# Set-up of a filter stage: factors in parts of 8, 8, 16 and 32 heads, a branch flag of its own, and routing's small operations moved

### What is the reference?

```python
# x: (128, 64, 1024); lengths, adapter ids: (128,); weight: (16, 1024, 1024)
dt = exp(log_dt);  A = -exp(log_A_real) + 1j * A_imag;  dtA = A * dt[:, None]
Ct = (C[..., 0] + 1j * C[..., 1]) * (exp(dtA) - 1.0) / A
K = 2.0 * einsum('hn,hnl->hl', Ct, exp(dtA[:, :, None] * arange(1024))).real   # a filter of 1024 taps per head
y = irfft(rfft(x, 2048) * rfft(K, 2048)[None], 2048)[..., :1024]               # causal convolution
y = (y + x * D[:, None]) * (arange(1024)[None, :] < length[:, None])[:, None, :]
x = x + y
x = x + einsum('bsi,boi->bso', x, weight[adapter_ids])                          # one matrix per batch
```

### What was edited?

Part 0 becomes 8 heads, and parts of 8, 16 and 32 follow; the filters are made in groups of 8, 8, 16, 16 and 16 heads. GpSimd makes the decay products of the first two parts only; VectorE makes those of the last two and all phase products. The flag for the length comes from a matmul of its own beside the first routing matmuls, and both branches wait for it alone. Of the routing's small operations, those up to the picked slots stay in set-up, after the factors of part 1; the rest goes into heads 1 to 3 of the stage, and its matmuls into heads 1 and 3 on TensorE. Two PSUM areas move. Loads of the matrix pieces come some heads later.

```diff
-GROUPS = 4
-GH = H // GROUPS
+PART_AT = (0, 8, 16, 32, H)
+GROUP_AT = (0, 8, 16, 32, 48, H)
+GROUPS = len(GROUP_AT) - 1
...
-        SINES_AT = {3: 0, 4: 1, 5: 2}
-        FILTERS_AT = {8: 1, 9: 2, 10: 3}
-        FIRST_MATRIX_AT = (18, 21, 24, 27)
+        STARTS_AT, TILES_AT = 1, 3
+        FILTERS_AT = {8: 2, 17: 3, 18: 4}
+        STORES_AT = {10: 2, 20: 3, 21: 4}
+        LAST_PIECE_AT = 24
+        FIRST_MATRIX_AT = (23, 26, 29, 32)
         SECOND_MATRIX_AT = (42, 46, 50)
-        LATE_LOADS = 28
+        LATE_LOADS = 30
...
# GpSimd
-            for hs in (FIRST, OTHERS):
+            def decay_rates(hs):
...
                 nc.gpsimd.tensor_tensor(big[5][:, hs, :], rate, sa, ALU.mult).then_inc(decays, 1)
                 nc.gpsimd.tensor_tensor(big[6][:, hs, :], rate, sb, ALU.mult).then_inc(decays, 1)
-                if hs == OTHERS:
-
-                    nc.gpsimd.tensor_tensor(big[0][:, hs, :], turns, sa, ALU.mult).then_inc(phases, 1)
-                    nc.gpsimd.tensor_tensor(big[4][:, hs, :], turns, sb, ALU.mult).then_inc(phases, 1)
-
+
+            pool.wait_ge(pars_ready, 1)
+            decay_rates(PARTS[0])
+
+            pool.wait_ge(e1_ready, 1)
+            decay_rates(PARTS[1])
...
# ScalarE
-            decay(FIRST, 2)
+            decay(PARTS[0], 2)
             for i, g in enumerate(PHASE):
-                sine(FIRST, g, 3 + i)
+                sine(PARTS[0], g, 3 + i)
             copy_filters(0)
-            decay(OTHERS, 4)
+            for i, g in enumerate(PHASE):
+                sine(PARTS[1], g, 6 + i)
+            decay(PARTS[1], 4)
...
+                rows_high(0)
+                copy_filters(1)
                 filter_high(0)
-                rows_high(0)
...
-                    if h in SINES_AT:
-                        sine(OTHERS, PHASE[SINES_AT[h]], 6 + SINES_AT[h])
+                    if h == 5:
+                        sine(PARTS[2], PHASE[0], 9)
+                        sine(PARTS[2], PHASE[1], 10)
+                    if h == 6:
+                        sine(PARTS[2], PHASE[2], 11)
+                        decay(PARTS[2], 6)
...
# VectorE
+            def phase_products(part):
...
+                go(V.tensor_tensor(g[part][4], wide(part, 1), sb, ALU.mult))
+                link(V.tensor_tensor(g[part][0], wide(part, 1), sa, ALU.mult))
+
+            def decay_products(part):
...
+                V.tensor_tensor(g[part][5], wide(part, 0), sa, ALU.mult).then_inc(decays, 1)
+                V.tensor_tensor(g[part][6], wide(part, 0), sb, ALU.mult).then_inc(decays, 1)
...
+            phase_products(0)
+            sine_phase(0)
+            cosine_phase(0)
+            second_phase(0)
 
             dve.wait_ge(routed, 1)
+            V.tensor_scalar(long_flag[0:1, :], long_ps[0:1, :], 1.0, None, ALU.min).then_inc(long_ready, 1)
+            go(V.tensor_copy(ranks[:, :], route_ps))
+            go(V.tensor_copy(cols[0:NA, 13:14], cols_ps[0:NA, :]))
+            scaled_sine(0)
+            scaled_cosine(0)
+            first_factor(0)
+            second_factor(0)
...
+            phase_products(1)
+            sine_phase(1)
+            add_skip(0)
+            cosine_phase(1)
+            second_phase(1)
+            scaled_sine(1)
+            scaled_cosine(1)
+            first_factor(1)
+            second_factor(1)
...
+            rows_low(0)
+            link(V.tensor_scalar(mask, step_row[:, :], len_f[:, 0:1], None, ALU.is_lt))
...
+            def factors(h):
+
+                if h == 3:
+                    phase_products(2)
+                if h == 4:
+                    sine_phase(2)
+                    cosine_phase(2)
+                if h == 5:
+                    second_phase(2)
+                    decay_products(2)
...
+                if h == 16:
+                    second_factor(3)
...
+                    if h == STARTS_AT:
+                        copy_rows()
+                    if h == STARTS_AT + 1:
+                        tile_marks()
+                    if h - 1 in FILTERS_AT:
+                        add_skip(FILTERS_AT[h - 1])
+                    factors(h)
+                    if h == TILES_AT:
+                        make_table()
...
-            dve.wait_ge(table_ready, 1)
-            long_ = dve.value_load(table[0:1, LONG_AT:LONG_AT + 1], min_val=0, max_val=1)
+            dve.wait_ge(long_ready, 1)
+            long_ = dve.value_load(long_flag[0:1, 0:1], min_val=0, max_val=1)
...
# TensorE
-            T.matmul(cols_ps[0:NA, 0:1], member[:, :], ones[:, 0:1], start=True, stop=True).then_inc(routed, 1)
+            T.matmul(cols_ps[0:NA, 0:1], member[:, :], ones[:, 0:1], start=True, stop=True)
+            T.matmul(long_ps[0:1, :], scal[:, 5:6], ones[:, 0:1], start=True, stop=True).then_inc(routed, 1)
...
+                pe.wait_ge(e1_ready, 2)
+                make_filters(1)
                 for h in range(H):
...
+                    if h == 0:
+
+                        pe.wait_ge(k_copied, 2)
+                    if h == STARTS_AT + 1:
+
+                        pe.wait_ge(rows_copied, 1)
+                    if h == TILES_AT + 1:
+
+                        pe.wait_ge(table_ready, 1)
                     if h + 1 < H:
                         turn_head(h + 1)
                     pe.wait_ge(u_low, h + 1)
                     products(h, width, 1, 0)
+                    if h == STARTS_AT:
+                        starts_and_rows()
+                    if h == TILES_AT:
+                        tile_rows()
...
-            pe.wait_ge(table_ready, 1)
-            long_ = pe.value_load(table[0:1, LONG_AT:LONG_AT + 1], min_val=0, max_val=1)
+            pe.wait_ge(long_ready, 1)
+            long_ = pe.value_load(long_flag[0:1, 0:1], min_val=0, max_val=1)
```

More of the change, by code:

```diff
@@ L45 @@
 STEP_AT = 2 * SLOTS
-LONG_AT = STEP_AT + TILES
+TABLE = STEP_AT + TILES
 MAKE = NA
@@ L90, in cond_resid_kernel @@
         len_f = place("len_f", [1], F32)
-        table = place("table", [LONG_AT + 1], I32)
+        table = place("table", [TABLE], I32)
+        long_flag = place("long_flag", [1], I32)
         live = place("live", [L // 4], I32)
@@ L124, in cond_resid_kernel @@
         picked = place("picked", [SLOTS], F32)
-        rows = place("rows", [LONG_AT + 1], F32)
+        rows = place("rows", [TABLE], F32)
+        ranks = place("ranks", [2 * NA], F32)
         d_col = place("d_col", [H], F32)
@@ L146, in cond_resid_kernel @@
         route_ps = prod_ps[:, 0, HALF:HALF + 2 * NA]
-        cols_ps = prod_ps[:, 0, HALF + 2 * NA:HALF + 2 * NA + 2]
-        tiles_ps = prod_ps[:, 0, HALF + 2 * NA + 2:HALF + 2 * NA + 2 + TILES]
-        rows_ps = prod_ps[:, 1, 0:2 * SLOTS + 1]
+        cols_ps = prod_ps[:, 0, HALF + 2 * NA:HALF + 2 * NA + 1]
+        long_ps = prod_ps[:, 0, HALF + 2 * NA + 1:HALF + 2 * NA + 2]
+        starts_ps = turned_ps[:, 1, 0:1]
+        rows_ps = turned_ps[:, 1, HALF:HALF + 2 * SLOTS]
+        tiles_ps = turned_ps[:, 1, 0:TILES]
         def sem(name):
@@ L160, in cond_resid_kernel @@
         decays = sem("decays")
-        phases = sem("phases")
         decays_done = sem("decays_done")
@@ L175, in cond_resid_kernel @@
         routed = sem("routed")
+        long_ready = sem("long_ready")
+        rows_copied = sem("rows_copied")
         tiles_counted = sem("tiles_counted")
@@ L208, in cond_resid_kernel @@
         FREE = BUFS
-        FIRST, OTHERS = slice(0, GH), slice(GH, H)
+        PARTS = [slice(a, b) for a, b in zip(PART_AT, PART_AT[1:])]
         PHASE = (1, 3, 4)
-        SINES_AT = {3: 0, 4: 1, 5: 2}
-        FILTERS_AT = {8: 1, 9: 2, 10: 3}
-        FIRST_MATRIX_AT = (18, 21, 24, 27)
+        STARTS_AT, TILES_AT = 1, 3
[3 more added lines that the diff above has]
+        FIRST_MATRIX_AT = (23, 26, 29, 32)
         SECOND_MATRIX_AT = (42, 46, 50)
-        LATE_LOADS = 28
+        LATE_LOADS = 30
         def g_buf(g):
-            return 0 if g == 0 else [h for h, at_g in FILTERS_AT.items() if at_g == g][0] % BUFS
+            return 1 if g < 2 else [h for h, at_g in FILTERS_AT.items() if at_g == g][0] % BUFS
         block = ctx.enter_context(nc.Block())
@@ L268, in store_filters @@
                     sp.wait_ge(k_ready, g + 1)
-                    sp.dma_start(kpad[GH * g:GH * g + GH, 0:L].rearrange("h (a b) -> a h b", b=RB),
-                                 kmat[0:RA, GH * g:GH * g + GH, :]).then_inc(k_stored[g], 16)
+                    hs = slice(GROUP_AT[g], GROUP_AT[g + 1])
+                    sp.dma_start(kpad[hs, 0:L].rearrange("h (a b) -> a h b", b=RB), kmat[0:RA, hs, :]
+                                 ).then_inc(k_stored[g], 16)
                 store_filters(0)
@@ L277, in _ @@
                     load_strip(h)
+                store_filters(1)
                 quarters = [(0, PIECES - 1, q) for q in range(4)] + [(1, k, q) for k in range(PIECES) for q in range(4)]
                 for h in range(BUFS, H):
[L281 to L287, removed]
+                    if h - 2 in STORES_AT:
```

(163 more changed lines are left out.)

14 lines of the change are left out of this document (4 added, 10 removed).

### What does the profiler show before the change?

One profiled execution on the slowest core, in us unless ns is written; L12 is line 12 of the kernel. 1 busy time (PEld: TensorE's weight loads), 2 busy tenths in 40 slices (PEclk: granted clock), 3 DMA queues, 4 the chain that ended last, 5 costly groups with the idle time before them and its releaser, 6 DMA issues.

```text
span 1328.5 us, 22396 instructions
## 1 busy us (share of the span) xinstructions
PE 1205.8 (91%) x6284; PEld 1054.8 (79%) x6285; DVE 985.6 (74%) x612; ACT 292.0 (22%) x288; POOL 346.3 (26%) x167
## 2 busy tenths in 40 slices
PE   0399999999999969899999989999997996999886
PEld 0299999999999967687878868788886885888775
DVE  7675368833665339999969999877879959959970
ACT  1243333333333311111121111211111121111111
POOL 5233333333333312211222221222221121121220
PEclk9999999999999989999999999999998997999898
DMA  7257787889877749766757766665766656656421
GB/s 193 67 180 223 221 282 245 242 284 280 271 250 234 244 127 223 174 167 165 174 149 175 174 172 160 171 166 140 184 147 150 165 136 159 161 148 158 109 72 42
DMA packets 154823, 238.59 MB, mean 180 GB/s; under 512 B 14098, under 2 KB 112530, under 8 KB 154770
## 3 DMA queue, kind: packets, MB, share of 16 engines
q1 hardware_dynamic: 90866, 134.60, 39.4%
q10 hardware_dynamic: 63904, 103.31, 26.5%
HBM read 170.46 MB, written 70.03 MB: 181 GB/s over the span
## 4 chain that ended last, share of the span: by engine, by line
issue 77%; POOL 14%; DVE 4%; PE 3%; DVEq 1%; POOLq 1%; ACT 0%
POOL t_split L367 6%; POOL u_split L374 6%; PE prod_ps L1035 3%; DVE wt L807 2%; DVE wt L803 1%; DVEq L886 0%; DVE turned L798 0%; POOL big L356 0%; DVEq L867 0%; DVE raw L796 0%; POOL big L355 0%; POOL big L360 0%; POOL big L359 0%; POOLq L363 0%; POOLq L376 0%
## 5 line engine op out<-in xcount | busy, mean ns | idle before, releaser
L1035 PE MATMUL prod_ps<-wt,u_split 128*128 x3312 | 771.9, 395 | 57.2 <-DVE wt L807 40.8
L1035 PEld LDWEIGHTS prod_ps<-wt,u_split 128*128 128x128 f32 x3312 | 632.6, 191 | 196.2 <-issue 63.9
L976 PE MATMUL prod_ps<-t_split,u_split 128*128 128x400 f32 (+7 forms) x2304 | 376.1, 320 | 10.9 <-issue 10.4
L976 PEld LDWEIGHTS prod_ps<-t_split,u_split 128*128 128x128 f32 x2304 | 362.8, 190 | 21.0 <-issue 10.7
L374 POOL TENSOR_TENSOR u_split<-plain,u_split 128x1024 fp32r<-128x1024 f32 x69 | 169.6, 2458 | 651.0 <-ACT u_split L484 651.0
L798 DVE STREAM_TRANSPOSE turned<-raw 128x2048 f32<-128x2048 f32 x64 | 262.5, 4102 | 2.2
L807 DVE TENSOR_TENSOR wt<-turned,wt 128x2048 f32 (+1 forms) x64 | 236.4, 3694 | 9.6 <-DVE wt L803 9.2
L367 POOL TENSOR_TENSOR t_split<-strip,t_split 128x1024 fp32r<-128x1024 f32 x64 | 155.7, 2433 | 286.9 <-ACT t_split L427 286.9
L860 DVE STREAM_TRANSPOSE plain<-xn 128x1024 f32<-128x1024 f32 x69 | 145.7, 2111 | 86.8 <-POOL u_split L374 80.6
L491 ACT COPY res<-prod_ps 128x1024 f32<-128x1024 f32 x69 | 70.1, 1017 | 477.9 <-issue 318.1
L772 DVE TENSOR_TENSOR u_split<-turned_ps,u_split 128x1024 fp32r<-128x1024 f32 x64 | 78.0, 1219 | 123.0 <-ACT u_split L433 123.0
(11 more groups left out here) (157 smaller groups left out, 120.0 us busy)
## 6 DMA issues: line engine op xcount, KB each, us to landing
raw<-in_L_cond_weight_dram SPq DMA_DIRECT2D x256, 256.0 KB, 4.7
xn<-x_dram ACTq DMA_DIRECT2D x138, 256.0 KB, 2.8
out_dram<-res ACTq DMA_DIRECT2D x138, 256.0 KB
x_in<-in_x_dram SPq DMA_DIRECT2D x64, 512.0 KB, 4.7
strip<-kpad_dram SPq DMA_DIRECT2D x64, 512.0 KB, 5.9
x_dram<-x_in ACTq DMA_DIRECT2D x64, 512.0 KB, 6.1
kpad_dram<-kmat SPq DMA_DIRECT2D x4, 64.0 KB, 5.0
c_sb<-in_L_cond_C_dram SPq DMA_DIRECT2D x1, 32.0 KB, 2.2
```

The lines of the kernel that those rows point to most:

```text
L976: ins = T.matmul(acc[:, lo:hi], u[:, lhs, m, :], t[:, rhs, lo - P * m:hi - P * m], start=(m == 0 and (lhs, rhs) == (0, 0)), stop=(P * m + ...
L1035: ins = T.matmul(prod_ps[:, s, HALF * half:HALF * half + HALF], u_split[s][:, lhs, c, :], wt[:, bass.ds(at_buf + at_w, HALF)], start=(c == ...
```

### What were the times without the change?

| what | value |
|---|---|
| time, median of 3 runs | 1329.36 us (1327.49 to 1329.81) |
| profiled execution: its time, its span | 1330.15 us, 1328.5 us |
| TensorE (matmul) busy | 1205.8 us, 91% |
| VectorE busy | 985.6 us, 74% |
| ScalarE busy | 292.0 us, 22% |
| GpSimd busy | 346.3 us, 26% |
| granted TensorE clock, mean | 0.974 |

### What was expected?

TensorE was taken to bound the filter stage; a start about 21 us earlier, less 3 us of routing on TensorE, with VectorE's later products hidden, gives 18 us: 1311.5 us, between 1305 and 1320.

### Did it help?

The kernel now needs 1.2% less time.

The changed kernel takes 1313.03 us (median of four runs, 1311.91 to 1314.02), the kernel before beside it 1329.59 us. The ratio is 0.9879 with a 95% interval of 0.9865 to 0.9893, so 16.6 us are gained. Run once more beside other kernels it took 1312.18 us, a ratio of 0.9877 (0.9861 to 0.9894). The profiled execution took 1312.65 us and has a span of 1310.6 us, 17.9 us less than before.

The account below looks back on a forecast made before the run.

Parts of the forecast that it names:

- 21 us of earlier start: Filter stage: TensorE's first product, at 62.11 us before the change, starts about 21 us earlier.
- 3 us of routing: Routing matmuls move into TensorE's filter stage, the table's taken at 1.49 us, the others the same: 3 us come back.
- TensorE bounds the stage: Filter stage: TensorE busy for all of 100 to 200 us, so an earlier first product moves the end by as much.
- GpSimd's wide products stretched the factor chain by some 10 us: Set-up: beside them a 0.69 us subtraction took 3.14 us, four steps in a row until 36.7, some 10 us lost.
- the table was late because of the factor chain: Set-up: the routing table waits for the factor chain of 16 heads, whose last step starts at 41.49 us.
- strongest way to a slower end: First 16 heads: delayed low parts stall TensorE some 1.5 us each, 24 us; 1335 us, with 0.04 for slower.
- VectorE's later products hide: Filter stage: VectorE has over 4 us free per 6.5 us head, so products of about 1 us per 512 columns hide.
- the second stage only shifts: After the filter stage: an earlier first product moves the end by as much; the sum has no term for the second stage.

Follow-up runs that it names:

- the table first: Changed kernel with only the flag undone: the branch again waits for the routing table, the routing's later operations and matmuls ahead of it; 1324.52 us, ratio 0.9967.

### Why was the prediction right, and where its sum was off?

The forecast was 1311.5 us, from 21 us of earlier start less 3 us of routing; measured were 1313.0. The mechanism held; the sizes of the earlier start and of the routing were off, a wait that the sum put at nothing came up in head 0, and the second stage took longer than before.

**The main cause is that two chains which both ended late were cut at once, so TensorE's first product starts at 38.67 us instead of 62.11.** One chain went from the routing table through the branch; the other from the factors through the strip of head 0. With the early flag alone the first product waited for the strip and started at 53.84 (time down by 4.4 us); with the narrower parts and lighter GpSimd work alone it waited for the table and started at 57.01 (down by 4.7). Only both together gave 38.67 and 16.6 us, or 17.2 in the repeat. The two gains alone add to 9.1 us.

**That TensorE bounds the stage** held: from 101 to 466 us it is busy for 365.00 of 365.00 us. So an earlier start carries through the whole stage.

**That GpSimd's wide products stretched the factor chain by some 10 us** held. With them put back beside the narrower parts, steps that take 0.3 to 0.4 us alone took 0.7 to 2.1 us, the first eight heads' factors ended 10 us later, the first product started at 47.86, and the kernel took 1319.68 us. Each stretched step lasts about as long as a GpSimd product beside it. The Trainium skill says so as a rule ("SBUF — State Buffer", Who interferes with whom): the second port pair is an exclusive lock held for a whole instruction, and the loser blocks; the 1.88 us steps beside products of 1.95 to 2.08 us agree. (Before the change the fourth stretched step ended at 37.2, half a microsecond after the 36.7 that the prediction gives, which is where GpSimd ended.)

**That the table was late because of the factor chain** was only part of it. In the kernel before, two of the table's last steps, of 80 columns, ran beside GpSimd's first strip subtractions (52.18 to 56.85):

```profile
52.28 2.30 DVE L761 TENSOR_SCALAR picked<-iota_f,rt 1x80 f32<-1x80 f32 x1
...
54.70 2.20 DVE L763 TENSOR_SCALAR picked<-picked 1x80 f32<-1x80 f32 x1
```

In the changed kernel the same two steps take 0.25 and 0.19 us, so some 4 us of the table's lateness came from there.

**The start 21 us earlier** was too small: it was 23.4. I had the first factors at 29.5, the second at 38 and the strip's high part at 41; they ended at 28.1, 36.2 and 38.6. I had taken 10 us off the first chain's 20.5 and shortened the rest by a third for half the width, which gives 7.0 us; it takes 6.6. From its start at 21.7 the rule gives 28.7, so the 29.5 that I wrote is 0.8 us later than its own working.

**The 3 us of routing on TensorE** were too much. I took the table's matmuls at the 1.49 us that they had cost in set-up; in the stage the same ten instructions take 0.85 us, right behind other products, and both routing heads together lengthen by 1.7 us.

**Put at nothing was a wait in head 0.** The prediction had it as its strongest way to a slower end: VectorE's later work, held up by GpSimd's strips, delays the low parts and TensorE stalls some 1.5 us in each of the first 16 heads. It came in one head only, and not by the products or the table's marks. TensorE waits 1.44 us for the low part of head 0's rows, and head 0 is 1.75 us longer than before (12.67 us from the first product to the transposition in head 1, against 10.92). The reason stands in VectorE's timeline of the changed kernel, beside GpSimd's first two strip subtractions:

```profile
38.70 4.72 POOL L380 TENSOR_TENSOR t_split<-strip,t_split 128x1024 fp32r<-128x1024 f32 x2 [9.18 <-ACT t_split L444]
...
38.89 2.23 DVE L786 COPY rt<-rt 128x8 f32<-128x8 f32 x1
41.03 0.15 DVE L787 TENSOR_TENSOR rt<-rt 128x8 f32<-128x8 f32 x1
...
41.22 2.23 DVE L789 TENSOR_TENSOR rt<-rt 128x16 f32<-128x16 f32 x1
...
44.33 1.22 DVE L766 TENSOR_TENSOR u_split<-turned_ps,u_split 128x1024 fp32r<-128x1024 f32 x1
```

The routing's small operations were to be ahead of GpSimd's strips, and most are; but the strip now comes at 38.7, and two of the last ones, of 8 and 16 columns, take 2.23 us instead of 0.15 to 0.17. The low part stands behind them in VectorE's order. Putting it first wasn't tried. Head 0's 1.75 us and the 1.7 us of routing make 3.5 us, of which 1.2 come back in later heads: 2.3 us of give-back in the stage, against 3 forecast. In a profile of the same kernel with 128 unused no-operations added, the wait was 2.19 us and the 36 products behind it took 7.44 us instead of 5.89, with the granted clock at 0.50 (1.2 GHz) from 46 to 49 us; so this wait can cost more than itself.

**That VectorE's later products hide** held: after head 0 TensorE never waits for them (50.00 busy of 50.00 us from 51 to 101). The room was smaller than the forecast's 4 us per head, though: before the change VectorE was busy for 51.05 of the 100 us from 100 on, which leaves 3.2 us in a head of 6.54. Over 4 us are free only in heads without factor work, where its two steps take 2.45 us.

**That the second stage only shifts** did not hold in full, and this is the step by which the gain ended under the forecast. It began 21.1 us earlier, but the spans differ by 17.9 us and the medians by 16.6: in the first profile of the changed kernel the second stage took 831.4 us, against 828.2 before. In a second profile of the same kernel it took 828.9, so the 3.2 us as such are not a fixed cost of the change. Moving VectorE's code by 64 or 128 instructions gave 830.3 and 831.6 us, 1312.1 and 1314.1 us in all, and left the nine small gaps on VectorE that I had suspected where they were. All four profiles of the changed program, shifted or not, have these gaps and a second stage of 828.9 us or more; the kernel before has none of them and a second stage of 828.2 us; the three kernels with a part of the change undone or made alone have none either, and 827.3 to 828.3 us. That the gaps are the cause isn't shown. Why the medians stay some 4 us short of the 21.1 us is open.

### What carries over to other kernels?

When an engine's first instruction has several conditions, list the time at which each is met: cutting one moves the start only to the next, and two changes that bring 4.4 and 4.7 us alone can bring 16.6 together. Keep a branch's condition out of a table that is finished late, so that the engine can take the branch while it would wait for something else anyway. Give the engine that shares a port with the critical one as little as possible while the critical chain runs, and put nothing that is needed later ahead of what the bound engine waits for now.

### What did the hardware show that was not expected?

A branch costs far more than the compare. From the table's last cast to the first product passed 4.5 us in the kernel before (57.56 to 62.11) and 4.9 us with the table first (52.08 to 57.01), with the strip ready long before. The cost isn't one of a late value alone: in the changed kernel VectorE comes to its branch at 46.20, 20 us after the flag was written, and stands still for 3.99 us, for nothing that the profile shows:

```profile
45.46 0.74 DVE L796 TENSOR_SCALAR live<-step_row,len_f 128x1024 uint8<-128x1024 f32 x1
...
50.19 1.23 DVE L766 TENSOR_TENSOR u_split<-turned_ps,u_split 128x1024 fp32r<-128x1024 f32 x1 [3.99 <-issue]
```

TensorE did not wait for this, and its own branch stands, in the order of its program, between 31.09 and 36.22, where it waited for the second part's factors. So the early flag doesn't make the branch cheap; it lets TensorE take it in idle time. The Trainium skill ("Advanced Engine Details and Errata", Control Flow Timing) has about 0.108 us for a compare-and-branch; the measured gap holds the load of the value and whatever the engine needs to go on in the other body. How it divides no run shows.

The lock with GpSimd catches the smallest instructions too: a copy of 8 columns took 2.23 us beside a strip subtraction and 0.15 to 0.17 us otherwise.

Two executions of one and the same kernel differ by 2.5 us in the second stage alone (831.4 and 828.9 us) while their filter stages agree to 0.2 us.
